# A transformer block: attention loops unrolled, context loaded transposed, all 16 heads weighed in one group

### What does this kernel compute?

```python
def xattn(query, ctx):                      # stages 1 and 3 (stage 3 is the same over windows of 128, here the whole sequence)
    q, k, v = query @ Wq.T + bq, ctx @ Wk.T + bk, ctx @ Wv.T + bv      # each as [B, 128, 16 heads, 16]
    scores = einsum('bqhd,bkhd->bhqk', q, k) / sqrt(16)
    out = einsum('bhqk,bkhd->bqhd', softmax(scores), v)
    return out.reshape(B, 128, 256) @ Wo.T + bo

def mha(x):                                 # first part of stage 4
    n1 = ln(x)
    mha_probs = softmax(mean(n1, axis=1) @ mha_rw + mha_rb)            # the unit gate, M = 2
    # per unit m: q, k, v of n1, softmax attention, projection by mha_wo[m]
    return x + einsum('btd,bm->btd', mha_out, mha_probs)

x = x + xattn(layernorm(x), ctx)
x = x + moe(layernorm(x))                   # 8 experts, the best two of each token, and a shared one
x = x + xattn(layernorm(x), ctx)
x = x + stage4(layernorm(x))                # mha, then two experts for each sequence
```

### What does the change do?

- The hardware loops of the three attention phases are gone: every step is straight-line code, and addresses and semaphore values are constants.
- The host passes the context as [2, 128, B, 128] (features on partitions). The 8 transposes of a group in PSUM (fills 2 and 3) are gone; ScalarE makes the high part from the loaded tile and GpSimd the low part (it was VectorE).
- The weighing of the 16 heads, four after each quarter's scores, becomes one group of 16 in quarter 1. ScalarE copies its result out in quarter 2, ahead of the high part of the finished output (it was quarter 3).
- The three bfloat16 parts of the maximum lie in a tile 128 wide (48 used, the rest zero), so that its transpose has 128 columns stationary (it was 48).
- The unit gate: 8 matmuls with N = 2 per group of mha become 2 with N = 8, after two small multiplications on VectorE.

```diff
-def steps(eng, n_steps, first_step, loop_first, program):
-    turns = (n_steps + first_step - loop_first) // BODY
...
-    with eng.Fori(0, turns) as turn:
-        for i in range(loop_first, loop_first + BODY):
-            program(i, turn)
...
-    FILLS0 = [2, 3, 0, 1, 4, 5, 6, 7, 8, 9] if U == 1 else [0, 1, 4, 5, 6, 7, "R", 8, 9]
+    FILLS0 = [0, 1, 4, 5, 6, 7, 8, 9] if U == 1 else [0, 1, 4, 5, 6, 7, "R", 8, 9]
-    FIRST_FILLS = [2, 3, 0, 1] if U == 1 else [2, 0, 1, 3]
+    FIRST_FILLS = [None, None, 0, 1] if U == 1 else [2, 0, 1, 3]
...
-        mparts = sb("mparts", [P, 2, PARTS, H], BF16)
+        mparts = sb("mparts", [P, 2, P], BF16)
...
# TensorE
-                    elif k in (2, 3):
-                        wait(pe, ctx_loaded[m % 2], at(m, 16, turn, 16 * (m // 2 + 1)))
-                        for b in range(G):
-                            last = pe.transpose(r[:, b * P:(b + 1) * P], ctx_in[:, m % 2, b, (k - 2) * P:(k - 1) * P], ident[:, :])
...
-                        wait(pe, mean_done, gr(2, m, turn))
-                        for b in range(G):
-                            for kc in range(KC):
-                                last = pe.matmul(r[:, b * U:(b + 1) * U], mean[:, kc, b:b + 1].to_broadcast([P, P]), rw[:, kc, :],
-                                                 start=(kc == 0), stop=(kc == KC - 1))
+                        wait(pe, gate_done, gr(2, m))
+                        for kc in range(KC):
+                            last = pe.matmul(r[:, 0:G * U], ones[:, :], gate[:, kc, :, :].rearrange("p b u -> p (b u)"),
+                                             start=(kc == 0), stop=(kc == KC - 1))
...
-                def weigh(i, j, turn):
+                def weigh(i):
-                    if j == 0:
-                        wait(pe, o_un_done, ub(1, i, turn))
-                        wait(pe, fill_freed, fl(m, 8 + b // 2, turn))
-                    wait(pe, exp_done, ub(4, i, turn, j + 1))
-                    for q in range(HB):
-                        h = HB * j + q
+                    wait(pe, o_un_done, ub(1, i))
+                    wait(pe, fill_freed, fl(m, 8 + b // 2))
+                    wait(pe, exp_done, ub(4, i, 4))
+                    for h in range(H):
+                        j, q = h // HB, h % HB
                         last = pe.matmul(PO[32 * q:32 * q + 32, j, :], v_aug[:, k, b, h, :], probs[:, i % 2, h, :], start=True, stop=True)
                     last.then_inc(pv_done, 1)
...
-                        if ub_valid(i - 1, turn):
-                            weigh(i - 1, j, turn)
+                        if j == 1 and ub_valid(i - 1):
+                            weigh(i - 1)
...
# ScalarE
+                def context_hi(m, c):
...
+                    act.activation(cT_hi[:, c, :], ctx_in[:, m % 2, c, :], ACT.Copy).then_inc(xT_hi_done, 1)
...
-                            wait(act, pv_done, ub(4, i - 2, turn, j + 1))
+                            if j == 0:
+                                wait(act, pv_done, ub(1, i - 1))
...
-                        if j == 3 and ub_valid(i - 1, turn):
-                            wait(act, pv_done, ub(4, i, turn))
+                        if j == 2 and ub_valid(i - 1):
+                            wait(act, pv_done, ub(1, i))
...
# GpSimd
+                    if U == 1 and r == 0 and ug_valid(m):
+                        for c in range(KC):
+                            wait(pool, xT_hi_done, gr(4, m, c - 3))
+                            pool.tensor_tensor(cT_lo[:, c, :], ctx_in[:, m % 2, c, :], cT_hi[:, c, :], ALU.subtract).then_inc(xT_lo_done, 1)
...
-    w = {"x": a["x"], "ctx": a["ctx_1024"]}
+    w = {"x": a["x"], "ctx": a["ctx_1024"].transpose(2, 0, 1).reshape(KC, P, B, P)}
```

More of the change, by code:

```diff
@@ L224, in attention_phase, with ub, gr, fl @@
         STACK = 16 * 2 * len(Q_SLOTS)
[L227 to L235, removed]
+        def ub(per, i, c=0):
+            return per * i + c
+        def gr(per, m, c=0):
+            return per * (m // U + 1) + c
+        def fl(m, k, c=0):
+            return fidx(m, k) + 1 + c
         def flat(tile):
             return tile[:, :, :].rearrange("p u b -> p (u b)")
[L240 to L248, removed]
+        def ug_valid(m):
+            return 0 <= m < NM
+        def ub_valid(i):
+            return 0 <= i < N
         with nc.Block() as block:
@@ L351, in product, with fill @@
                     return last
-                def fill(m, k, turn):
-                    if not ug_valid(m, turn) or not has(m, k):
+                def fill(m, k):
+                    if not ug_valid(m) or not has(m, k):
                         return
@@ L391, in fill, with scores @@
                     last.then_inc(fill_ready, 1)
-                def scores(i, j, turn):
+                def scores(i, j):
                     k, b = i // G % 2, i % G
@@ L397, in scores @@
                     if b % 2 == 0 and j == 0:
-                        wait(pe, stacked[k][b // 2], at(m, STACK, turn, STACK * (m // 2 + 1)))
-                    wait(pe, max_done, ub(4, i, turn, j - 1))
+                        wait(pe, stacked[k][b // 2], STACK * (m // 2 + 1))
+                    wait(pe, max_done, ub(4, i, j - 1))
                     for h in range(HB * j, HB * j + HB):
@@ L439, in turn_normalised, with program @@
                     last.then_inc(oT_ready, 1)
-                def program(i, turn):
+                def program(i):
                     d = i - 2
@@ L459, in program @@
                             last.then_inc(o_turned, 1)
-                        if j == 1 and ub_valid(i + 1, turn):
-                            wait(pe, mpart_done, ub(4, i + 2, turn))
-                            wait(pe, mT_done, ub(1, i + 1, turn))
-                            wait_apart(pe, o_tok_done, ub(1, d + 1, turn), pe_passed)
-                            pe.transpose(X[0:PARTS * H, 0:P // 2].bitcast(BF16), mparts[:, (i + 1) % 2, :, :].rearrange("p a h -> p (a h)"),
-                                         identb[:, :]).then_inc(mT_ready, 1)
@@ L467, in program @@
-                        if ub_valid(i - 1, turn):
-                            weigh(i - 1, j, turn)
-                        if j == 2 and ub_valid(d, turn) and r in (1, 2):
-                            turn_normalised(i, turn)
+                        if j == 1 and ub_valid(i + 1):
+                            wait(pe, mpart_done, ub(4, i + 2))
+                            wait(pe, mT_done, ub(1, i + 1))
+                            wait_apart(pe, o_tok_done, ub(1, d + 1), pe_passed)
+                            pe.transpose(X[:, 0:P // 2].bitcast(BF16), mparts[:, (i + 1) % 2, :], identb[:, :]).then_inc(mT_ready, 1)
@@ L472, in program @@
+                        if j == 1 and ub_valid(i - 1):
+                            weigh(i - 1)
+                        if j == 2 and ub_valid(d) and r in (1, 2):
+                            turn_normalised(i)
                         if r == 0:
                             if j == 0 and v_late:
-                                fill(m - 1, 9, turn)
-                            fill(m, FIRST_FILLS[j], turn)
+                                fill(m - 1, 9)
+                            fill(m, FIRST_FILLS[j])
@@ L476, in program @@
                         elif r in (1, 2) and j in (0, 2):
-                            fill(m, 2 + 2 * r + j // 2, turn)
+                            fill(m, 2 + 2 * r + j // 2)
                         elif r == 3 and j == 0 and has(m, "R"):
-                            fill(m, "R", turn)
+                            fill(m, "R")
                         elif r == 3 and j == v_slot(m):
-                            fill(m, 8, turn)
-                        if j == 3 and ub_valid(d, turn):
-                            wait(pe, oT_lo_done, ub(1, d + 1, turn))
+                            fill(m, 8)
@@ L484, in program @@
+                        if j == 3 and ub_valid(d):
+                            wait(pe, oT_lo_done, ub(1, d + 1))
                             u = (d // G) % U
@@ L487, in program @@
                         if r == 3 and j == 3 and not v_late:
-                            fill(m, 9, turn)
-                steps(pe, N, first_step, loop_first, program)
+                            fill(m, 9)
+                for i in range(first_step, N + 4):
+                    program(i)
             @block.scalar
@@ L526, in part2, with program @@
+                def part2(m, k):
+                    if not ug_valid(m):
                         return
                     t, c = (k - 4) // 2, k % 2
-                    wait(act, fill_freed, fl(m, k, turn))
+                    wait(act, fill_freed, fl(m, k))
                     act.activation(parts[t][:, m % 2, c, 1, :], rest[:, k % 2, :], ACT.Copy).then_inc(part2_done, 1)
-                def program(i, turn):
+                def program(i):
                     m, r = (i + 7) // G, (i + 7) % G
@@ L548, in program @@
```

(105 more changed lines are left out.)

318 lines of the change are left out of this document (156 added, 162 removed).

### What does the profiler show before the change?

The page is one execution under the profiler, slowest core; times in us unless marked ns, Lnnn a source line. Parts: engine busy times, 40 slices in busy tenths (PEclk is TensorE's granted clock), DMA queues, the critical chain, the costliest instruction groups (busy, mean ns, idle before and its releaser), DMA issues. The chain is left out here.

```text
span 4074.0 us, 108288 instructions
## 1 busy us (share of the span) xinstructions
PE 3525.6 (87%) x32452; PEld 2845.8 (70%) x32453; DVE 2562.5 (63%) x5724; ACT 1710.0 (42%) x3522; POOL 1468.0 (36%) x2973
## 2 busy tenths in 40 slices
PE   6999992689899993898898499999999994779999
PEld 4676762579799993666665377777776773679998
DVE  5776767744344443777775477777777775954444
ACT  3555550133333331455554255555555552013333
POOL 3333337066233334555552333333333333301110
PEclk9999995599999996999999699999999997579999
DMA  5665554445222225677774444444444443423332
GB/s 134 150 155 142 144 130 149 124 92 114 76 75 76 76 73 135 164 183 179 177 170 108 95 129 121 128 120 125 119 127 123 122 122 100 139 88 94 93 95 84
DMA packets 719529, 493.83 MB, mean 121 GB/s; under 512 B 85081, under 2 KB 706521, under 8 KB 719337
## 3 DMA queue, kind: packets, MB, share of 16 engines
q1 hardware_dynamic: 683161, 438.57, 41.0%
q0 software_dynamic: 36176, 52.66, 5.1%
HBM read 192.79 MB, written 93.46 MB: 70 GB/s over the span
## 5 line engine op out<-in xcount | busy, mean ns | idle before, releaser
L539 ACT ACTIVATE mha_probs<-mha_ST 128x512 f32<-128x512 f32 x512 | 304.1, 594 | 305.6 <-PE mha_ST L414 300.6
L1567 DVE TENSOR_TENSOR experts_xT_lo<-experts_PX,experts_xT_hi 128x256 fp32r<-128x256 f32 x264 | 112.1, 425 | 481.8 <-ACT experts_xT_hi L1549 481.8
L1544 ACT ACTIVATE experts_hid<-experts_PH 128x512 f32<-128x512 f32 x264 | 157.9, 598 | 559.1 <-PE experts_PH L1504 559.1
L539 ACT ACTIVATE xattn_probs<-xattn_ST 128x512 f32<-128x512 f32 x512 | 303.8, 594 | 200.6 <-PE xattn_ST L414 199.9
L695 DVE TENSOR_REDUCE xattn_nmax<-xattn_S 128x4 f32<-128x512 f32 x512 | 346.4, 680 | 12.7 <-PE xattn_S L402 12.2
L695 DVE TENSOR_REDUCE mha_nmax<-mha_S 128x4 f32<-128x512 f32 x512 | 339.4, 681 | 8.0 <-PE mha_S L402 7.5
L1528 PE MATMUL experts_PY<-experts_wd_hi,experts_hT_hi 128*128 x1056 | 318.9, 302 | 0.1
L1528 PE MATMUL experts_PY<-experts_wd_lo,experts_hT_hi 128*128 x1056 | 297.5, 282 | 0.0
L1528 PE MATMUL experts_PY<-experts_wd_hi,experts_hT_lo 128*128 x1056 | 296.9, 281 | 0.0
L428 PE MATMUL xattn_PO<-xattn_probs,xattn_v_aug 128*32 128x128 f32 x4096 | 225.9, 295 | 0.0
L402 PE MATMUL mha_S<-mha_ks,mha_qs 96*128 96x128 bf16 x2048 | 205.7, 224 | 20.4 <-DMA mha_ks<-mha_k_parts 18.8
(11 more groups left out here) (299 smaller groups left out, 10347.0 us busy)
## 6 DMA issues: line engine op xcount, KB each, us to landing
xattn_qs<-xattn_q_parts SPq DMA_DIRECT2D x384, 128.0 KB, 2.7
xattn_ks<-xattn_k_parts SPq DMA_DIRECT2D x384, 128.0 KB, 2.6
mha_qs<-mha_q_parts SPq DMA_DIRECT2D x384, 128.0 KB, 2.5
mha_ks<-mha_k_parts SPq DMA_DIRECT2D x384, 128.0 KB, 2.6
expert_rows_scratch<-experts_y_out SPq DMA_DIRECT2D x136, 128.0 KB, 1.9
xattn_ctx_in<-in_ctx SPq DMA_DIRECT2D x32, 512.0 KB, 5.2
x_scratch<-xattn_y_out SPq DMA_DIRECT2D x128, 128.0 KB, 2.0
route_x_in<-x_scratch SPq DMA_DIRECT2D x32, 512.0 KB, 4.5
```

The costliest lines, as they stand in the source:

```text
L539: act.activation(probs[:, i % 2, HB * j:HB * j + HB, :].rearrange("p h q -> p (h q)"), ST[j % 2][:, :], ACT.Exp, scale=float(HD) ** -0.5). ...
L1544: act.activation(hid[:, i % 2, :], PH[i % 2][:, :], ACT.Gelu).then_inc(gelu_done, 1)
L1567: dve.tensor_tensor(xT_lo[:, k, :, :].rearrange("p c t -> p (c t)"), PX[k][:, 0:D], xT_hi[:, k, :, :].rearrange("p c t -> p (c t)"), ALU.s ...
```

### What were the times without the change?

| what | value |
|---|---|
| profiled execution, its own time / span | 4076.02 us / 4074.0 us |
| TensorE (PE) busy | 3525.6 us, 87% of the span |
| VectorE (DVE) busy | 2562.5 us, 63% |
| ScalarE (ACT) busy | 1710.0 us, 42% |
| GpSimd (POOL) busy | 1468.0 us, 36% |
| granted TensorE clock, mean | 0.91 of full speed |
| 200 to 500 us (loop of the first phase), PE busy | 94.05, 91.57 and 94.56 us of each 100; granted clock 0.97, 0.93, 0.95 |
| 500 to 600 us (straight-line end of it), PE busy | 94.83 us; granted clock 1.00 |
| 2400 to 3300 us (mha), PE busy | 94.29 to 96.64 us of each 100; granted clock 0.97 to 1.00 |
| one exp of four heads (ACT, 128x512) | 594 ns |
| one maximum of four heads (DVE, 128x512) | 680 ns |
| turning the maximum (PE, 48 columns stationary) | 237 ns, median of xattn |
| DVE oT_lo (128x256) | 419 ns |

### What happened to the run time?

Change in run time: -0.81%.

The changed kernel took 4052.75 us (median of 5 runs, 4048.82 to 4058.09), the kernel before 4084.84 us beside it. The ratio is 0.9919, 95% interval 0.9903 to 0.9936: 0.8% faster, some 32 us, where 125 us were forecast.

The account below looks back on a forecast made before the run. TensorE was taken to bound the attention phases. Savings of 30 (loops) + 15 (clock) + 35 (context) + 25 (gate) + 20 (weighing, net) = 125 us gave 3965 us, between 3890 and 4045, with chance 0.90 of faster.

Parts of the forecast that it names:

- Loops and clock: Unrolled attention loops: idle at the turns gone, 30 us (xattn some 20, mha about 10); higher granted clock, 15 us.
- Context transposes: Two xattn phases: 16 groups of 8 transposes taken off TensorE, 32 x 1.1 = 35 us saved.
- gate: In mha: 16 groups of gate matmuls, about 2 us each, become cheap, saving some 25 us.
- The premise: Attention: TensorE busy 91 to 97 of every 100 us; time spared counts nearly in full if ScalarE and VectorE keep up.
- The wider transpose of the maximum: Attention phases: widening the transpose of the maximum changes little; no size given.
- The weighing: 256 attention steps: one group of 16 saves 64 to 130 us, new waits cost 60 to 90; net gain about 20.
- the wait for oT_lo: Quarter 2 without fill, about one step in four: a new TensorE wait of up to 1.3 us before the output product.
- The way to slower: Wait of 1.3 us for oT_lo in nearly every step, 333 us against 230 us savings, about 4190 us; slower: chance 0.06.
- smaller ones: Quarters 0 and 1: TensorE waits behind VectorE, smaller than 1.3 us, counted within the 60 to 90 us in all.

### Why was the prediction wrong?

The forecast was 3965 us, a gain of 125 us; the gain was 32 us. Its mechanisms were all seen, but one term was sized badly enough to undo the sum, and a second by half. **The main cause of the outcome: weighing all 16 heads in one group in quarter 1 saves TensorE about 0.43 us in each of 256 steps, and takes back more in waits. Quarters 2 and 3 are left with too little to do while ScalarE and VectorE prepare the output product, and ScalarE copies the weighed values (o_un) ahead of that product's operand (oT_hi). With the weighing put back into quarters, the copy of o_un back in quarter 3 and all else of the change kept, the kernel took 4021.3 us against 4052.8 us.**

Term by term:

- *Loops and clock, 45 us forecast: nearly right in sum, 38 us, and not in its parts.* Unrolling alone took the kernel from 4089.3 to 4051.4 us. The gaps of up to 3.11 us at the turns went, and in the first phase the granted clock rose from 0.95 to 1.00 (mean of 100 to 500 us). In the profiled executions 30 us of it lie in the first xattn phase and 4 in the second; mha, where 10 us were expected, is 9 us longer, at a mean clock of 0.96 after 0.98. The profiled execution of the kernel before ran 13 us under its median, so the loss in mha is not shown, but no gain is seen either.
- *Context transposes, 35 us, and gate, 25 us: half of it came, 30 us* (4051.4 with unrolling alone, 4021.3 with everything but the group). The traces put 8 and 7 us of it in the two xattn phases (those of stages 1 and 3), where 35 us were expected of the context, and 22 us in mha, where only the gate and the wider transpose of the maximum act. The gate's own cost came nearly as forecast: from its first matmul to the next group 1.81 us with the old one and 0.47 us with the new one, 16 x 1.34 = 21 us against 25. The clock rose with it (0.96 to 0.99), and other waits grew, so that how much of the 22 us is the gate's own stays open. In the first phase the transposes of the context had stood in quarters 0 and 1, where the turning of the maximum waits for VectorE's o_tok (the finished output, not yet turned); without them that wait grew from 6.7 us to 12.5 us between 140 and 520 us. It is the same error as with the group: work of TensorE was counted as pure cost where it was also cover.
- *The premise, that TensorE bounds all three phases: not so in the second.* The prediction took TensorE to be busy 91 to 97 us of every 100 in all three phases; in the second, from 1600 to 2000 us, it was busy 343.3 of 400 us before, and neither unrolling (4 us) nor the context (7 us) gave there what it was counted for.
- *The wider transpose of the maximum, little:* 237 ns became 0.22 us.
- *The weighing, +20 us net: wrong, -31 us.* Its gain was forecast well: 64 to 130 us, and the group takes 1.01 us where four took 1.44, some 105 to 110 us in all. The Trainium skill, "TensorEngine Tiling (Array Packing)", Key Properties, says that changing the tiling mode drains the engine. The trace fits it, as one entry instead of four costs 0.43 us less for the same 16 matmuls; it does not show the draining itself. The mis-sized term is the waits. They were forecast at 60 to 90 us; gain and loss together make some 105 + 31 = 136 us. In the profiled executions TensorE's idle time is 762 us with the group and 585 us with the weighing in quarters, 177 us more, and the wait for oT_lo alone (the low part of the finished output, which the output product needs) is 124 us with the group and 15 us without it.

Why too small: first, the wait for oT_lo was expected at about one step in four, up to 1.3 us. Its length was nearly right (1.24 us, 1.9 at the longest), its number was not. It came 36, 29 and 57 times in the three phases, 122 times in 256 steps, and cost 33.0, 30.1 and 61.2 us. The way to slower that the prediction named, this wait in nearly every step, came half true. (Its 4190 us took 230 us as the most that could be saved; its own largest terms, 30, 20, 35, 25 and 130, give 240, and so 4183.) A fill (the projection work spread over the steps) that is only a transposition of 0.45 us does not cover such a chain, and the step with it still waited 0.80 us. Second, "smaller ones" in quarters 0 and 1 were not small: TensorE waited up to 1.49 us for o_tok in the first phase, 17.9 us between 140 and 520 us after 3.3 us, and in 950 us of mha it waited 25.4 us for o_tok, 17.8 for y_bias and 13.5 for the parts of the maximum (before: 13.4, 3.0 and 3.4).

Two more kernels show that it is the arrangement and not the grouping. With ScalarE's copy of oT_hi put ahead of the copy of o_un, and nothing else changed, the kernel took 4010.3 us, 42 us less, and less than with the weighing in quarters. With the group in quarter 2, where it covers the chain in those steps that have no fill, and o_un copied in quarter 3, it took 3994.8 us, 58 us less than the changed kernel; as oT_hi is copied first there too, 16 us of that are the place of the group. The prediction had named the copy of o_un ahead of oT_hi as part of the chain; it did not price the other order. In the kernel before, the group with the copy of o_un in quarter 2 changed nothing (ratio 0.9993, 0.9981 to 1.0005). Not settled: how much of the differences within mha is due to the granted clock; in the first phase, at a clock of 1.00 in both kernels from 100 to 500 us, the swap of the copies alone still gave 18 us.

### What carries over to other kernels?

In a pipeline where one engine is busy 95% of the time, a group of its work that is moved is two changes: what the group costs, and what it had covered. Before moving it, write down for each chain through the other engines (here turning, ScalarE, VectorE, product) how long it takes and which work of the busy engine stands beside it, step by step and not on average; then put the new group where the longest chain had the least cover. Look as well at what the moved work drags along: here the copy of o_un, ready a quarter earlier, was put ahead of oT_hi and so into the chain, and its order alone was worth 42 us. And a falling busy share beside a nearly constant span is the sign to look at waits: here 241 us of busy time went and 214 us of idle time came.

### What did the runs show of the hardware?

**A gap costs more than its length.** In the kernel before, TensorE stands idle for 3.11 us at a turn of the hardware loop (318.0 to 321.4 us). Then follow about 9 us in which the matmuls take 1.6 times as long, at the lower of the two clock levels (1.2 GHz instead of 2.4; granted clock 0.51): four 128x128 transposes are at 1.06 us instead of 0.63.

```profile
322.24 1.06 PE L458 MATMUL xattn_X<-ident,xattn_o_un 128*128 128x128 f32 x4
...
321.40:331.40 10.00, 9.58 (x74) 7.09 (x75) 4.94 (x10) 3.66 (x8) 0.00 (x0) 0.51 0.35 96
```

The Trainium skill, "TensorE: Matmul & The Clock Gate", Loop structure matters more than you think, says that the loop nest decides whether the matmuls stay at the high clock, and its bad example is a nest that leaves TensorE idle between them. The first phase agrees: with idle gaps at the turns of the loop its clock is 0.95, unrolled 1.00.

**Unrolling did not keep the clock up in mha.** There the changed kernel has a clock of 0.96:

```profile
2265.00:3390.00 1125.00, 945.63 (x11524) 786.04 (x11524) 835.42 (x1789) 586.96 (x1189) 400.99 (x908) 0.96 0.47 121
```

and with the weighing in quarters it has 0.99:

```profile
2260.00:3350.00 1090.00, 1008.59 (x11516) 744.56 (x11516) 835.61 (x1780) 577.53 (x1188) 395.09 (x906) 0.99 0.48 123
```

**The clock falls right behind the old gate, without any gap.** In the kernel with nothing but the loops unrolled, timeline of PE and busy time of the stretch:

```profile
2390.02 1.95 PE L377 MATMUL mha_R<-mha_rw,mha_mean 128*128 128x2 f32 x16
2391.82 0.38 PE L395 MATMUL mha_S<-mha_ks,mha_qs 96*128 96x128 bf16 x4
...
2393.71 0.65 PE L421 MATMUL mha_PO<-mha_probs,mha_v_aug 128*32 128x128 f32 x8
...
2394.00:2398.00 4.00, 4.00 (x37) 3.31 (x29) 1.13 (x3) 0.80 (x4) 0.00 (x0) 0.62 0.42 138
```

The gate's matmuls, 2 columns each, take 1.80 us up to the next group, TensorE is not idle anywhere, and from 2393.7 us on a group of 8 takes 0.65 us instead of 0.43. Of the 15 gates that I compared between 2300 and 3320 us, 14 are followed by such a fall: the granted clock is 1.00 in the 5 us ahead and 0.59 to 0.79 in the 8 us from the gate's first matmul on. In the looped kernel before it is 6 of 15, in the changed kernel 9 of 15, and with the new gate of 0.47 us and the weighing in quarters none of 15. So the clock in mha goes with the gate at least as much as with unrolling. That the gate is the cause was not tested by a kernel of its own: the kernel with quarters differs from the unrolled one also in the width of the maximum's transpose.

In the changed kernel the new gate alone does not explain it. At 2390.24 us its gate takes 0.57 us, the scores follow, TensorE waits 0.83 us, and then the group takes 1.59 us to the next start instead of 1.01:

```profile
2392.26 0.22 PE L440 MATMUL mha_X<-identb,mha_mparts 128*128 128x128 bf16 x1 [0.83 <-POOL mha_mparts L840]
2392.41 1.66 PE L403 MATMUL mha_PO<-mha_probs,mha_v_aug 128*32 128x128 f32 x32
2394.00 0.61 PE L379 MATMUL mha_S<-mha_ks,mha_qs 96*128 96x128 bf16 x4
```

A difference of 0.02 in the mean clock over 1100 us is, by an estimate that takes time to go with the clock, up to 22 us; with the same matmuls PE was busy 16 us longer in mha at 0.96 (unrolled only) than at 0.98 (before). That is as much as several of the effects sought here, so phases have to be compared with the clock beside them.

**The second xattn phase hardly moved in any kernel** (613.0 us before, 602.4 to 604.6 us in all four kernels that have the context turned). In the changed kernel GpSimd's parts of the maximum are TensorE's largest recurring wait there, 46.0 us between 1500 and 2230 us (43.1 us before); what bounds that phase was not tested.
